# A two-layer graph kernel: the first layer's rows are normalised in one operation, and work moves between VectorE, ScalarE and GpSimd

### What does this kernel compute?

```python
deg = max((adj != 0).sum(-1), 1)              # adj: 4096 x 4096 of zeros and ones; x: 4096 x 256
# first layer
a_norm = dinv * (adj + I) * dinv              # dinv = rsqrt(deg), by rows
x = layernorm(x + relu((a_norm @ x + x) @ W + b))
# second layer, adj_a = adj_b = adj
attn_a = sigmoid(concat([adj @ x, x]) @ Wa.T + ba); attn_b = the same with Wb, bb
h = x @ W_sa
e = where(adj != 0, exp(-leaky_relu(s_left[:, None] + s_right[None, :], 0.01)), 0)
x_a = (e / (e.sum(1) + 1e-5)) @ h
x_b = adj @ (x @ W_gcnb) + b_gcnb
x = layernorm(x + sigmoid(attn_a * x_a + attn_b * x_b))
```

### Which lines change?

In the first layer the normalised row comes from one VectorE operation: GpSimd works out scale and shift, where the shift now comes from the mean and from one element of the row. The row has two buffers, ScalarE makes its high part, and the low part and the last two dots come a tile later. The vectors of the dots are changed once at the start, from sums over their 256 columns, so that the dots of the shifted row are the wanted ones. ScalarE takes the fourth conversion unit and has another order; the second four transposes stand between units 1 and 2. In the closing part the bias product is fp32r with two rows instead of fp32 with one, three of four residuals move to GpSimd, and the orders differ.

```diff
+            def norm_shift(m, i):            # GpSimd
+                pool.wait_ge(s_c0, TILE0 * m + AGGR0)
+                pool.tensor_scalar(shift[:, i:i + 1], mv[:, i, 0:1], MEAN, u[:, i, ONES:ONES + 1], ALU.mult, ALU.add)\
+                    .then_inc(s_shift, 1)
+                norm_scale(i, s_c0, TILE0 * m + AGGR0, s_rstd0, m)
...
+                pool.tensor_scalar(shift[:, i:i + 1], shift[:, i:i + 1], rstd[:, i:i + 1], SHIFT, ALU.mult, ALU.mult)\
+                    .then_inc(s_shift, 1)
...
+            def row_high(m, i):              # ScalarE
+                act.wait_ge(s_c0, TILE0 * m + 4)
+                after(act, s_x1out[i], 8 * (m - i))
+                act.copy(x1p[:, i, 0:D], u[:, i, :]).then_inc(s_x1h, 1)
...
-            def tile(m, t, prev):            # ScalarE
+            def tile(m, t, slot, before, late=(2, 3)):
                 if there(m):
-                    to_bytes(m, t, 0)
-                    to_bytes(m, t, 1)
-                copy_words(m - 1, prev, (t - 1) % TPB, 0)
+                    copy_words(m, slot, t, 0)
+                    for q in late:
+                        to_bytes(m, t, q)
+                if there(m - 1):
+                    last_unit(m - 1, before, (t - 1) % TPB)
                 if there(m):
-                    to_bytes(m, t, 2)
-                    to_bytes(m, t, 3)
-                copy_words(m - 1, prev, (t - 1) % TPB, 1)
+                    copy_words(m, slot, t, 1)
+                if there(m + 1):
+                    to_bytes(m + 1, (t + 1) % TPB, 0)
+                if there(m - 2):
+                    row_high(m - 2, t % 2)
+                if there(m + 1):
+                    to_bytes(m + 1, (t + 1) % TPB, 1)
...
+            def row(m, t):                   # VectorE
+                dve.wait_ge(s_shift, 2 * m + 2)
+                dve.tensor_scalar(u[:, i, :], u[:, i, :], rstd[:, i:i + 1], shift[:, i:i + 1], ALU.mult, ALU.add)\
+                    .then_inc(s_c0, 1)
...
             def normed(m, t):
-                dve.tensor_scalar(ui, ui, mv[:, i, 0:1], rstd[:, i:i + 1], ALU.subtract, ALU.mult)\
-                    .then_inc(s_c0, 1)
-                dve.tensor_scalar(shift[:, i:i + 1], u[:, ONES:ONES + 1], SHIFT, None, ALU.mult).then_inc(s_shift, 1)
-                dve.tensor_scalar(x1p[:, i, 0:D], ui, shift[:, i:i + 1], None, ALU.add).then_inc(s_c0, 1)
+                row(m, t)
                 dot(m, t, 0)
-                dve.scalar_tensor_tensor(out=x1p[:, i, D:2 * D], in0=ui, scalar=shift[:, i:i + 1],
-                                         in1=x1p[:, i, 0:D].bitcast(F32), op0=ALU.add, op1=ALU.subtract)\
-                    .then_inc(s_x1, 1)
                 dot(m, t, 1)
+            def row_low(m, t):
+                dve.tensor_tensor(x1p[:, i, D:2 * D], u[:, i, :], x1p[:, i, 0:D].bitcast(F32), ALU.subtract)\
+                    .then_inc(s_x1, 1)
+            def row_end(m, t):
+                row_low(m, t)
+                dot(m, t, 2)
+                dot(m, t, 3)
             def tile(m, slot, t):
                 if there(m - 2):
-                    combined(m - 2, e)
+                    combined(m - 2, (t - 2) % TPB)
+                    moments(m - 2, (t - 2) % TPB)
                 to_float(m, slot, t, 0)
-                if there(m - 2):
-                    moments(m - 2, e)
+                if there(m - 3):
+                    row_end(m - 3, (t - 3) % TPB)
                 to_float(m, slot, t, 1)
                 if there(m - 2):
-                    normed(m - 2, e)
+                    normed(m - 2, (t - 2) % TPB)
                 to_float(m, slot, t, 2)
-                if there(m - 2):
-                    dot(m - 2, e, 2)
-                    dot(m - 2, e, 3)
-                to_float(m, slot, t, 3)
...
             def tile(m, i):                  # TensorE
-                if there(m):
-                    for h in range(2):
-                        turn(m, i, h)
                 for unit in range(UNITS):
+                    if there(m) and unit % 2 == 0:
+                        turn(m, i, unit // 2)
                     sum_unit(m - 1, (i - 1) % 2, unit)
...
-                pe.matmul(qA_last[t][:, 0:D], ones4[0:1, :], bgB[0:1, :], start=False, stop=True,
+                pe.matmul(qA_last[t][:, 0:D], onesr[0:2, :], bias[0:2, :], start=False, stop=True,
                           skip_group_check=True).then_inc(s_qA4, 1)
```

More of the change, by code:

```diff
@@ L33 @@
 SHIFT = 1.0 / 15.0
+MEAN = -16.0
 FOLD = -1.0 / 240.0
-TILE0 = 8
+TILE0 = 4
 AGGR0 = 3
@@ L96, in two_layer_graph_kernel @@
         rstd = keep("rstd", [P, 2], F32)
+        vfold = keep("vfold", [P, 2, 4], F32)
         lg = keep("lg", [P, 2, 2], F32)
@@ L147, in two_layer_graph_kernel @@
         ones4, _, at = sb("ones4", [P, P], F32, at=at)
+        onesr, _, at = sb("onesr", [P, P], F32R, at=at)
+        bias_hi, _, at = sb("bias_hi", [P, D], F32R, at=at)
+        bias, _, at = sb("bias", [P, D], F32R, at=at)
+        assert at <= a_slB + (NB - 2) * CHUNK * mybir.dt.size(F32)
         w4, _, at = sb("w4", [P, TPB, D], F32, at=a_X)
@@ L220, in two_layer_graph_kernel @@
         s_af0 = sem("s_af0")
+        s_af3 = sem("s_af3")
         s_mm = sem("s_mm")
@@ L227, in two_layer_graph_kernel @@
         s_dots = sem("s_dots")
+        s_dot = sem("s_dot")
         s_x1out = [sem(f"s_x1out{i}") for i in range(2)]
@@ L250, in two_layer_graph_kernel @@
         s_shift = sem("s_shift")
+        s_vsum = sem("s_vsum")
+        s_vfold = sem("s_vfold")
+        s_x1h = sem("s_x1h")
         s_foldc = sem("s_foldc")
@@ L335, in two_layer_graph_kernel @@
         LATE = (NG - SPILL - 2, NG - SPILL)
-        LATE_STEP = 13
+        LATE_STEP = 16
         LATE_TILES = (NG - 2) * PACK
-        SL_STEP = 11
+        SL_STEP = 14
         def there(m):
@@ L406, in stream @@
                     raw_in(m, t)
-                if there(m - 5):
-                    tile_out(m - 5, (t - 5) % TPB)
+                if there(m - 4):
+                    tile_out(m - 4, (t - 4) % TPB)
                 if there(m - 1):
@@ L460, in _ @@
             xs_in(1, 1)
-            for m in range(NT + 1, NT + 3):
-                stream(m, m % TPB)
+            stream(NT + 1, 1)
             xs_in(2, 2)
+            stream(NT + 2, 2)
+            xs_in(3, 3)
+            xs_in(4, 4)
             stream(NT + 3, 3)
-            xs_in(3, 3)
-            stream(NT + 4, 0)
-            xs_in(4, 4)
             xs_in(5, 5)
@@ L527, in _ @@
             pool.memset(ones[:, :], 1.0).then_inc(s_const, 1)
-            for c, v in enumerate((-0.5, -1.0, EPS_NORM, 1.0, 0.0)):
+            for c, v in enumerate((-0.5, -1.0, EPS_NORM, 1.0, 0.0, 4.0 * EPS_NORM)):
                 pool.memset(consts[:, c:c + 1], v).then_inc(s_const, 1)
-            pool.wait_ge(s_const, 7)
+            pool.wait_ge(s_const, 8)
             pool.affine_select(out=ident[:, :], in_=ident[:, :], compare_op=ALU.not_equal, fill=1.0,
@@ L618, in _ @@
                 low(k, k)
+                if k == 2:
+                    fix(NT - 2, 0)
                 if k == 5:
-                    norm_scale(1, s_c0, TILE0 * (NT - 1) + AGGR0, s_rstd0, NT - 1)
-                if k == 9:
+                    norm_shift(NT - 1, 1)
+                if k == 14:
                     fix(NT - 1, 1)
@@ L645, in _ @@
             last = (NB - 1) * TPB
-            pool.memset(ones4[:, :], 1.0).then_inc(s_one4, 1)
+            pool.wait_ge(s_em, NB * NT)
+            pool.memset(ones4[0:2, :], 1.0).then_inc(s_one4, 1)
+            pool.tensor_scalar(bias_hi[0:2, :], bgB[0:2, :], 1.0, 0.0, ALU.mult, ALU.add).then_inc(s_one4, 1)
+            pool.wait_ge(s_one4, 2)
+            pool.tensor_tensor(bias[0:2, :], bgB[0:2, :], bias_hi[0:2, :].bitcast(F32), ALU.subtract)\
+                .then_inc(s_one4, 1)
+            pool.tensor_scalar(onesr[0:2, :], ones4[0:2, :], 1.0, 0.0, ALU.mult, ALU.add).then_inc(s_one4, 1)
+            pool.wait_ge(s_one4, 4)
+            pool.tensor_scalar(bias[0:1, :], bias_hi[0:1, :].bitcast(F32), 1.0, 0.0, ALU.mult, ALU.add).then_inc(s_one4, 1)
             pool.wait_ge(s_xe4, 16 * TPB)
@@ L651, in _, with residual4, scale4 @@
                 pool.wait_ge(s_xl4, 1 + t)
-                pool.tensor_scalar(xe4[:, t, D:2 * D], xe4[:, t, D:2 * D], 0.5, None, ALU.add).then_inc(s_xl4, 1)
+                pool.tensor_tensor(xe4[:, t, 0:D], xe4[:, t, 0:D], xe4[:, t, D:2 * D], ALU.add).then_inc(s_xl4, 1)
                 pool.wait_ge(s_xl4, 2 + t)
-                pool.tensor_tensor(xe4[:, t, 0:D], xe4[:, t, 0:D], xe4[:, t, D:2 * D], ALU.add).then_inc(s_x4, 1)
-            for t in range(TPB):
+                pool.tensor_scalar(xe4[:, t, 0:D], xe4[:, t, 0:D], 2.0, 1.0, ALU.mult, ALU.add).then_inc(s_x4, 1)
+            def residual4(t):
+                pool.wait_ge(s_th4, t + 1)
+                pool.wait_ge(s_x4, t + 1)
+                pool.tensor_tensor(r4[:, t, :], w4[:, t, :], xe4[:, t, 0:D], ALU.add).then_inc(s_r4, 1)
```

(167 more changed lines are left out.)

46 lines of the change are left out of this document (17 added, 29 removed).

### Where does the old version spend its time?

The page is one execution under the profiler, slowest core; times in us unless marked ns, Lnnn a source line. Parts: engine busy times, 40 slices in busy tenths (PEclk is TensorE's granted clock), DMA queues, the critical chain, the costliest instruction groups (busy, mean ns, idle before and its releaser), DMA issues.

```text
span 956.9 us, 19742 instructions
## 1 busy us (share of the span) xinstructions
PE 941.2 (98%) x5530; PEld 835.6 (87%) x5530; DVE 690.7 (72%) x1387; ACT 667.8 (70%) x1233; POOL 572.0 (60%) x767
## 2 busy tenths in 40 slices
PE   7999999999999999999999999999999999999996
PEld 7999999999999788888888888888888888888885
DVE  4778888888888743587567657757757766875784
ACT  5876576665662787877877877777787787677773
POOL 0267667777766565565656565655555665565665
PEclk9999999999999999999999999999999999999999
DMA  9799999898885144443353333424333342434322
GB/s 315 206 326 363 367 324 296 286 301 289 291 289 166 55 171 171 176 167 135 135 208 135 116 142 114 148 104 129 128 133 130 104 164 99 154 104 148 121 93 72
DMA packets 54044, 176.42 MB, mean 184 GB/s; under 512 B 6354, under 2 KB 20466, under 8 KB 45170
## 3 DMA queue, kind: packets, MB, share of 16 engines
q1 hardware_dynamic: 54002, 175.94, 53.9%
HBM read 159.12 MB, written 16.79 MB: 184 GB/s over the span
## 4 chain that ended last, share of the span: by engine, by line
PE 97%; DVE 1%; DMA 1%; ACT 0%; issue 0%; SPq 0%; POOL 0%; POOLq 0%; DVEq 0%; ACTq 0%
PE bank L1267 25%; PE bank L1372 12%; PE bank L1373 12%; PE bank L1376 12%; PE bank L1357 12%; PE bank L1356 12%; PE bank L1390 4%; PE bank L1255 3%; PE bank L1307 3%; PE bank L1292 1%; DMA X_in<-in_x_dram 1%; PE bank L1429 0%; PE bank L1436 0%; DVE st L1214 0%; DVE r L1211 0%
## 5 line engine op out<-in xcount | busy, mean ns | idle before, releaser
L608 POOL TENSOR_TENSOR elo<-em,ehi 128x512 fp32r<-128x512 f32 x256 | 338.2, 1321 | 249.8 <-ACT ehi L774 249.8
L1030 DVE SCALAR_TENSOR_TENSOR em<-bank,qsr,af 128x512 f32<-128x512 f32 x256 | 191.2, 749 | 180.7 <-ACT bank L765 175.9
L1267 PE MATMUL bank<-X,af 128*128 128x256 f32 x2048 | 253.1, 284 | 0.0
L1267 PEld LDWEIGHTS bank<-X,af 128*128 128x128 f32 x2048 | 247.4, 192 | 0.0
L761 ACT ACTIVATE af<-adjw 128x512 fp32r (+1 forms) x256 | 161.3, 630 | 100.4 <-PE bank L1357 89.6
L1372 PE MATMUL bank<-ehi,xs 128*128 128x512 f32 x512 | 199.7, 390 | 1.1 <-ACT ehi L774 1.1
L1356 PE MATMUL bank<-af,xs 128*128 128x512 f32 x512 | 199.9, 390 | 0.0
L1357 PE MATMUL bank<-af,xs 128*128 128x512 f32 x512 | 199.7, 390 | 0.0
L1373 PE MATMUL bank<-ehi,xs 128*128 128x512 f32 x512 | 199.6, 390 | 0.0
L765 ACT ACTIVATE bank<-slB,nsr 128x512 f32 (+1 forms) x256 | 173.0, 676 | 5.8 <-DVE em L1030 5.8
L774 ACT CAST ehi<-em 128x512 fp32r<-128x512 f32 x256 | 155.2, 606 | 6.8 <-DVE em L1030 6.7
(11 more groups left out here) (143 smaller groups left out, 1057.2 us busy)
## 6 DMA issues: line engine op xcount, KB each, us to landing
raw<-in_adj_dram SPq DMA_DIRECT2D x128, 512.0 KB, 5.5
xs<-x_parts SPq DMA_DIRECT2D x64, 1024.0 KB, 4.9
x_parts<-x1p SPq DMA_DIRECT2D x32, 256.0 KB, 5.6
xe<-x_parts SPq DMA_DIRECT2D x32, 256.0 KB, 3.8
X_in<-in_x_dram SPq DMA_DIRECT2D x8, 512.0 KB, 9.3
xres<-in_x_dram SPq DMA_DIRECT2D x32, 128.0 KB, 5.5
adj_spill<-adjw SPq DMA_DIRECT2D x2, 2048.0 KB, 10.8
adjw<-adj_spill SPq DMA_DIRECT2D x2, 2048.0 KB, 9.5
```

The source lines that it names most:

```text
L608: pool.tensor_tensor(elo[:, k % EH_SLOTS, :], em[:, k % EM_SLOTS, :], ehi[:, k % EH_SLOTS, :].bitcast(F32), ALU.subtract).then_inc(s_elo, 1)
L1030: dve.scalar_tensor_tensor(out=em[:, k % EM_SLOTS, :], in0=e1x[0 if first else k % 2][:, :], scalar=qsr[:, col:col + 1], in1=af[:, k % AF_ ...
L1267: ins = pe.matmul(bank[i][:, 0:D], af0[:, unit, j * P:(j + 1) * P], X[:, unit * JU + j, part * D:(part + 1) * D], start=(unit == 0 and j = ...
```

### How long did it take before?

| | |
|---|---|
| median of the runs | 959.48 us |
| the profiled execution's own time | 958.73 us |
| its span | 956.9 us |
| TensorE busy | 941.2 us, 98% |
| VectorE busy | 690.7 us, 72% |
| ScalarE busy | 667.8 us, 70% |
| GpSimd busy | 572.0 us, 60% |
| chain that ended last | TensorE 97% |

### What was expected?

TensorE was taken to bound both layers, the steady part unchanged; 959.5 - 1.1 (crossing) - 1.8 (closing part) = 956.6 us. The forecast was 956.7 us, 8 times in 10 between 955.0 and 959.3 us.

### Did it help?

The edit cost 1.2% of the run time.

The changed kernel is slower: 971.14 us median of 4 runs (968.17 to 974.04) against 959.64 us for the kernel before on the same chip (959.05 to 966.03), a ratio of 1.0117, 95% interval 1.0096 to 1.0137. The profiled execution, the fastest of the four, took 968.17 us; its span is 966.4 us against 956.9 us before, so 9.5 us are to be found in the two traces.

A forecast was written before the change was run, and what follows sets the result against it.

The forecast's parts named there:

- The steady part of the first layer stays as it is: First layer: ScalarE's work rises to 7.0 us of TensorE's 8.54 us tile period, should fit, so no time changes.
- The strongest way to the slower side: First layer: ScalarE's new order comes 0.2 us late in each of 31 tiles, 6.2 us, giving 962.8 us; slower had 0.11.
- The wait of 1.1 us at the crossing to the second layer goes: Crossing: VectorE has some 1.5 us less ahead of the first mask, so TensorE's wait for the first ehi goes, 1.1 us.
- The closing part gives 1.5 to 2 us: Closing part: four bias products at 0.13 us instead of 0.62 save 1.96 us; counted as 1.5 to 2 us, GpSimd being busier.
- The residual was to leave VectorE's chain: Closing part: the residual moves off VectorE's chain onto GpSimd, which becomes busier; no separate size given.
- The column sums cost nothing: Start of the kernel: the fold's column sums run beside the first sums and cost nothing visible.
- VectorE loses three row operations: First layer: VectorE loses one conversion and three row operations, saving nothing there, as the period does not wait for it.

### Why was the prediction wrong?

The forecast was 956.7 us, faster; measured were 971.1 us, 1.2% slower. The main cause: the change's order of ScalarE converts the bytes of a tile right before TensorE transposes them, so that at each of the two 2 MB stores that move a slot of adj out to memory (the spill) a delay of nearly 4 us in the loads of adj went through to TensorE, as waits of 3.3 and 3.2 us. With the stores cut in four pieces each the kernel took 962.1 us; with the stores whole and ScalarE's conversions a tile ahead (and the row stores back in their old place) 962.4 us.

- The steady part of the first layer stays as it is, since ScalarE's work fits into the period of a tile: this step failed. Its sum was good: 7.0 us of 8.54 us were forecast, and the trace shows 38.4 us busy in 50, or 6.6 us of 8.54. From 150 us to the second layer TensorE indeed never waits. But whether an engine's work fits in a period says nothing about how late its input may come. Before, ScalarE converted two quarters of the next tile ahead of the current word copies, and had 3.5 us in hand even at a spill, after waiting 4.94 us for a load. The new order had 0.6 us: delays of 3.89 and 3.75 us became waits of TensorE of 3.31 and 3.16 us. The loads also went out later, from 83.14 us on where it was 72.31 us, because their buffers come free only when ScalarE has converted what is in them. That cost 7.1 us up to the second layer in the trace, 6.5 us of it in two waits, and more in an execution in which the clock fell behind them. The profile of the kernel before showed the warning: 16.6 us of ScalarE's idle time ahead of the conversions were put down to the loads, and none of it reached TensorE; I did not ask what had absorbed it.
- The strongest way to the slower side was to be ScalarE late by 0.2 us in each of 31 tiles, 962.8 us: the right engine and the right place, but it is late in two tiles by 3.3 and 3.2 us and in no other.
- The wait of 1.1 us at the crossing to the second layer goes: that wait did shrink, to 0.3 us, but the crossing as a whole became dearer, so this step failed too. I counted the operations ahead of the first mask, and there the new order is no hindrance. I did not look at those ahead of the next thing TensorE needs, the combined row of tile 31 that frees its second accumulator's bank. The low part and two dots of tile 30 came ahead of it and took 3.15 us, so that TensorE waited 3.0 us, and then ran some 3.7 us at near half clock (granted 0.62 and 0.53, that is for the most part the lower of its two levels, 1.2 GHz). The first block took 78.4 us after 74.7 us; with the combined row put ahead of the low part and the two dots 75.2 us, and the wait of 3.0 us was gone.
- The closing part gives 1.5 to 2 us, by four bias products that save 1.96 us: right in kind, off in size. A bias product takes 0.31 us, not the 0.13 us of its neighbours, and only three of the four stood in the chain before, so they give 3 x 0.31 = 0.9 us. The closing part is 1.2 us shorter; the other 0.3 us come behind the third product. The residual was to leave VectorE's chain: it did, but it and GpSimd's scales stand in the chain instead, and it takes 0.72 us there after 0.44 us on VectorE.
- The column sums cost nothing: no wait of TensorE points at them.
- VectorE loses three row operations: it loses two, four before and two after (the row and its low part). Nothing hung on it, as VectorE is not what the period waits for.

The account closes: 7.1 us up to the second layer, 3.6 us in its first block and -1.2 us in the closing part are 9.5 us, the difference of the spans. With the two stores cut in pieces and the combined row put first at the crossing, the kernel took 958.7 us against 959.4 us before, ratio 0.9988 (0.9977 to 0.9999): what is left of the change once both faults are mended.

What stays open: why the clock fell behind the two spill stores' waits in one trace (3.2 and 2.8 us) and not in another (3.3 and 3.2 us), while it fell behind the 3.0 to 3.1 us at the crossing in all three traces read there. It accounts for some of the spread from 968 to 974 us, but each run's share was not measured. Open too are 0.4 us of the first layer that stay with the stores in pieces.

### What carries over to other kernels?

When a reordering moves a producer closer to its consumer, compare two numbers, not one: the work against the period, and the lead against the longest delay of the input, which here came from two 2 MB stores put between loads, four tiles apart. Idle time that costs nothing in the old trace may be idle time that a lead absorbed, so look up what stood in hand behind it before the lead is spent; and here the burst was mended as well by cutting it up (962.1 us) as by giving the lead back (962.4 us). At a change of stage list everything the bounding engine needs next, in its order, for the second need can be the one that an exchange has pushed back. Where one queue issues loads and stores in program order, a store that waits holds up the loads behind it: a kernel that took 962.4 us took 1059.4 us with that store one tile earlier.

### What did the runs show of the hardware?

- At the crossing two VectorE operations with two SBUF inputs took 1.48 us each, against 0.42 to 0.46 us for dots just ahead of them, when they began during a GpSimd operation of 1.3 us on SBUF; each ended 0.3 us after GpSimd's did. A dot that began 0.2 us before GpSimd's next operation took 0.42 us. The Trainium skill, "SBUF — State Buffer", section "SBUF: two separate sides", says that the two engines share a pair of ports, which a GpSimd operation that reads SBUF and a VectorE operation with two SBUF inputs each hold for the whole instruction, whichever starts first. The trace agrees: GpSimd's operation ran from 322.57 to 323.85 us, and VectorE's subtraction for the low part began at 322.65 and ended at 324.13.
- After a wait of 3.0 us TensorE's granted clock was 0.62 and 0.53 in two stretches of 2 us and then 1.00. The Trainium skill, "TensorE: Matmul & The Clock Gate", section "What's actually happening", says that the clock has two levels, 1.2 and 2.4 GHz. By that, values between are stretches that hold both; the trace agrees, with 0.43 us and 0.23 us for the same matmul.
- The 2 MB store held up loads of 512 KB, so that ScalarE waited 3.9 and 3.7 us, while the same bytes in pieces of 512 KB, one a tile, cost it 0.4 us in all, with the DMA engines at a share of 0.98 and 346 GB/s from 100 to 150 us.
- A matmul of 256 columns over two rows in fp32r took 0.31 us in the chain of waits, and one over a single row in plain fp32 was two instructions of 0.31 us each, while fp32r matmuls of 258 columns over 128 rows beside them took 0.13 us.
